# Two units of short matmuls back to back, the long matmuls and weightings behind them

**Profiler page.** The page is one execution under the profiler, slowest core; times in us unless marked ns, Lnnn a source line. Parts: engine busy times, 40 slices in busy tenths (PEclk is TensorE's granted clock), DMA queues, the critical chain, the costliest instruction groups (busy, mean ns, idle before and its releaser), DMA issues. The chain is left out here.

```text
span 3387.2 us, 52835 instructions
## 1 busy us (share of the span) xinstructions
PE 1929.3 (57%) x16662; PEld 1170.2 (35%) x16662; DVE 1917.5 (57%) x9265; ACT 847.3 (25%) x1810; POOL 1021.3 (30%) x1086
## 2 busy tenths in 40 slices
PE   2799999999979999999968798000000000000000
PEld 1477677777745555455544454000000000000000
DVE  7655555555524444011125422168988888889885
ACT  1355555555410000010100101022222222222321
POOL 6000000000000000500000003677777777777751
PEclk8799999999989999999989899555555555555555
DMA  3142424242468885988858267322222222222110
GB/s 104 51 175 116 174 116 174 116 174 116 174 242 282 273 272 176 334 279 271 272 177 288 65 227 270 89 55 54 55 54 55 54 55 54 55 55 54 52 39 14
DMA packets 271036, 484.00 MB, mean 143 GB/s; under 512 B 29120, under 2 KB 239934, under 8 KB 264454
## 3 DMA queue, kind: packets, MB, share of 16 engines
q1 hardware_dynamic: 232310, 409.22, 34.4%
q0 software_dynamic: 34624, 70.83, 8.1%
q10 hardware_dynamic: 3920, 2.03, 0.2%
HBM read 354.49 MB, written 127.54 MB: 142 GB/s over the span
## 5 line engine op out<-in xcount | busy, mean ns | idle before, releaser
L1307 PE MATMUL bank<-l_slot,parts 128*128 128x512 f16 (+1 forms) x4550 | 905.4, 358 | 42.4 <-DMA l_slot<-adj 24.0
L1660 POOL DMA_INDIRECT g_ring<-table,g_source x764 | 725.1, 949 | 262.5 <-issue 243.8
L1307 PEld LDWEIGHTS bank<-l_slot,parts 128*128 128x128 f16 x4550 | 400.4, 99 | 487.9 <-DMA l_slot<-adj 24.5
L802 ACT ACTIVATE b_batch<-bank 128x1000 f16<-128x1000 f32 (+1 forms) x400 | 393.9, 987 | 422.0 <-PE bank L841 422.0
L841 PE MATMUL bank<-b_hot_code_b,b_hot_low_b 64*128 64x125 f16 x3136 | 435.4, 407 | 1.7 <-ACT b_batch L802 1.7
L855 PE MATMUL bank<-b_batch,parts 128*128 128x128 f16 (+1 forms) x6250 | 407.1, 219 | 2.0 <-issue 2.0
L855 PEld LDWEIGHTS bank<-b_batch,parts 128*128 128x128 f16 x6250 | 345.2, 98 | 149.7 <-issue 149.3
L1470 POOL CAST place_i<-place 128x25 int32<-128x25 f32 x1 | 0.2, 207 | 1252.6 <-POOLq L84 1252.6
L1722 ACT ACTIVATE parts<-g_ring,g_c 128x128 f32<-128x128 f32 x764 | 227.4, 386 | 412.0 <-DVE g_c L1880 412.0
L1414 DVE SCALAR_TENSOR_TENSOR l_acc<-bank,rcnt,l_acc 128x128 f32<-128x128 f32 x200 | 56.9, 344 | 424.9 <-PE bank L1318 424.9
L1347 ACT ACTIVATE l_sums<-bank,unscales 128x512 f32<-128x512 f32 (+1 forms) x91 | 57.6, 633 | 949.5 <-PE bank L1307 949.5
(11 more groups left out here) (296 smaller groups left out, 2167.5 us busy)
## 6 DMA issues: line engine op xcount, KB each, us to landing
l_slot<-adj SPq DMA_DIRECT2D x60, 1664.0 KB, 7.2
adj<-b_batch SPq DMA_DIRECT2D x49, 2000.0 KB, 6.9
l_slot<-adj SPq DMA_DIRECT2D x60, 1536.0 KB, 6.8
l_slot<-sum_adj SPq DMA_DIRECT2D x18, 1664.0 KB, 9.0
l_slot<-sum_adj SPq DMA_DIRECT2D x18, 1536.0 KB, 9.4
sum_adj<-b_total SPq DMA_DIRECT2D x49, 400.0 KB, 11.5
g_ring<-table,g_source POOLq DMA_INDIRECT x764, 2.5
l_column<-sum_adj SPq DMA_DIRECT2D x6, 1664.0 KB, 12.3
```

Source lines behind the costliest of these rows:

```text
L802: act.activation(batch[:, e, 0:n, :, at:at + 4], banks[:, area:area + n * 512].rearrange("p (h n c) -> p h c n", h=n, c=P)[:, :, 0:C, :], ...
L1307: one = pe.matmul(bank, now[:, a, part, :], slot[hb % slots][:, 0:n, (a - a0) * NB:(a - a0 + 1) * NB], start=(k == 0 and a == 0 and part = ...
L1660: pool.indirect_dma_start(l.ring[:, k, t, :], None, table, bass.IndirectOffsetOnAxis(l.source[:, k, t:t + 1], 0)) \
```

**Timings so far.**

| | before |
|---|---|
| time, median of 3 runs | 3388.73 us (3387.89 to 3393.3) |
| the profiled execution: its time, its span | 3389.34 us, 3387.2 us |
| TensorE busy over the span | 1929.3 us (57%) |
| short matmuls (L841), whole span | 3136, busy 435.4 us |
| long matmuls (L855), whole span | 6250, busy 407.1 us |
| evictions (L802), whole span | 400, busy 393.9 us |

**Task.**

```python
def _rgcn_conv(h, src, dst, edge_types, W, root, bias):
    seg = dst * R + edge_types                       # R = 5
    sums = jax.ops.segment_sum(h[src], seg, num_segments=N_NODES * R).reshape(N_NODES, R, -1)
    cnt = jax.ops.segment_sum(jnp.ones(...), seg, num_segments=N_NODES * R).reshape(N_NODES, R, 1)
    mean = sums / jnp.maximum(cnt, 1.0)
    return jnp.einsum('nrd,rde->ne', mean, W) + h @ root + bias
```

**Change tried.** TensorE's order in a pass goes by two places at a time: the units of both places stand first, and the long matmuls, the transposition, the root product and the weightings of the two places follow in the order they had. The programs of the other engines are as they were.

```diff
                 def one_pass(t, e):
                     weighs, n = due(t, 2), places(t)
-                    for x in range(n):
+                    for two in range(0, n, 2):
                         if has(t, 0):
-                            count(t, x)
-                        if x and has(t, 1):
-                            aggregate(t - 1, 1 - e, (x - 1) * R * MATMULS // (n - 1), x * R * MATMULS // (n - 1))
-                        if has(t, 2):
-                            if x == turn_at(t)[0]:
-                                turn(t - 2)
-                            if x == turn_at(t)[2]:
-                                root_product(t - 2)
-                        for back, r in weighs.get(x, ()):
-                            weigh(t - back, r, (e + back + r) % 2)
+                            count(t, two)
+                            count(t, two + 1)
+                        for x in (two, two + 1):
+                            if x and has(t, 1):
+                                aggregate(t - 1, 1 - e, (x - 1) * R * MATMULS // (n - 1), x * R * MATMULS // (n - 1))
+                            if has(t, 2):
+                                if x == turn_at(t)[0]:
+                                    turn(t - 2)
+                                if x == turn_at(t)[2]:
+                                    root_product(t - 2)
+                            for back, r in weighs.get(x, ()):
+                                weigh(t - back, r, (e + back + r) % 2)
```

**Outcome.** Change in run time: -1.1%.

The changed kernel takes 3350.73 us (median of 4 runs, 3348.1 to 3353.73) against 3388.31 us before (4 runs): 0.9886 of the time, 95% interval 0.9869 to 0.9904, or 37.6 us less. The profiled execution took 3348.1 us, its span is 3346.0 us.

A forecast was written before the change was run, and what follows sets the result against it. The prediction took TensorE to bound the fused stage, so tighter packing of its stream counts. Joining saves 0.14 us on short matmuls plus 0.11 to 0.15 on long ones; 24 x 7 x 0.27 = 45 us gives 3343 us, between 3328 and 3358.

The forecast's parts named there:

- the switches: Fused stage: changes between short and long matmuls; seven new pairs in each of 24 tiles, 0.25 to 0.29 us a pair.
- TensorE sets the pace of the stage: Fused stage, 250 to 900 us: TensorE busy in every microsecond at clock 1.00, VectorE and ScalarE about half of it.
- nothing new would make it wait: Fused stage: evictions of 1.00 us each fit a pair's period of about 3.9 us; VectorE has slack in every tile.
- The term for the short matmuls: Two lone units of eight short matmuls take 2.08 us, two joined 1.94, so joining saves 0.14 us.
- The term for the long matmuls: Joining two groups of long matmuls saves about 0.11 to 0.15 us more; seventeen take 1.06 us, their weight loads 0.95.
- The rival: Second eviction of each pair holds the next by some 0.3 us: 58 us lost against 45, about 3401 us; slower 0.03.
- The prediction's own argument against it: With a copy of sums, the second eviction ends 3.3 us after its pair's start, before the next pair at about 3.9.

**Why the prediction was right, and both terms of its gain a little too large.**

The kernel took 3350.7 us where 3343 us had been forecast, within 3328 to 3358 us; 37.6 us were gained of an expected 45.

- Main cause. TensorE loses time whenever its stream changes between the short matmuls on 64 rows and the long ones on 128 rows, and in the traces the next group's first weight load then begins only with its first matmul, not during the group before. The change makes 168 such changes there and back fewer, seven in each of 24 tiles, and gains 0.231 us with each, 38.9 us in the stage (33.79 to 32.17 us a tile). That it is the rows, and not the order as such, is shown: with the short matmuls put on 128 rows, four a unit, the old order took 3305.29 us and the joined order 3307.8 us, so that joining gained nothing, and the old order was already 90 us faster than the kernel before (3395.6 us beside it). And one 128-row matmul set into the middle of each joined pair cost 0.47 us a pair, two 64-row ones only their own 0.23 us. The prediction counted the switches rightly but did not say what in a switch costs time. How the 0.231 us divides between the load itself and anything else that TensorE does at a change of rows was not separated.
- That TensorE sets the pace of the stage, and that nothing new would make it wait, was right: from 250 to 850 us it was busy in every microsecond at a granted clock of 1.00, and its waits for evictions were 7.8 us before and after, all outside that stretch.
- The term for the short matmuls was put at 0.14 us a pair, read from the pair that already stood at each handover of tiles. It came out slightly smaller: over the stretch from 250 to 845 us a lone unit takes 1.037 us on average and a joined pair 1.948, so a pair gains 0.126.
- The term for the long matmuls was put at "about 0.11 to 0.15 us more". It came out at the lower end, 0.107: 34 in one run take 2.005 us against 2 x 1.056 for 17 alone, and where a weighting or a transposition stands between the two groups the gain is the same to 0.002 us. The upper figure of 0.15 added a guess to the 0.11 that the weight loads showed. With 0.126 + 0.107 in place of the 0.27 us a pair that was forecast, the sum is 24 x 7 x 0.233 = 39 us, what the stage gained.
- The rival, that the second eviction of each pair would hold up the next pair, did not occur. The prediction's own argument against it, that the second eviction ends before the next pair starts, holds for most pairs, by 0.8 us and more, but not for the first of a tile, whose second eviction ended 0.08 us after the next pair had begun. What saved it there is that a unit needs only the eviction of the unit two before it, so the next pair could start after the first eviction.

The Trainium skill, page "TensorEngine Tiling (Array Packing)", section Tiling Modes, Key Properties, states that a change of tiling mode, not merely of the tile, drains TensorE. The traces fit this, though they do not show a drain as such: the weight loads stand still 0.41 us at each change from 64 to 128 rows, 361 times in the kernel before, and 2 times once both kinds have 128. There and back cost 0.23 us here.

The Trainium skill, page "TensorE: Matmul & The Clock Gate", section Step-by-step: what each phase is for, says that weight loads are pulled ahead of matmuls still in flight where the row groups don't conflict or the load goes to a background buffer. The traces agree here too: with 128 rows throughout, the first load of a group began 0.22 us before its first matmul, and with the change of rows only together with it.

**What to carry to other kernels.**

Where TensorE alternates between matmuls on part of the rows and on all of them, count the changes: each there and back cost 0.23 to 0.24 us here, also where a weighting or a transposition on 128 rows lay between, so group work of one kind as far as the PSUM areas and the evictions allow. Look in the timeline of the weight loads for idle time ahead of each group; where the loads started with the matmul instead of before it, grouping paid 0.23 us a pair, and where they already ran ahead it paid nothing. Price such a gain by the place in the trace where two groups already stand together, and take no more for the other kind than its weight loads show.

**What the runs showed of the hardware that was not expected.**

- The short matmuls don't run at the clock. Sixteen take 2.01 to 2.02 us both in the first tile, where the granted clock was 0.56 in the stretch from 120 to 140 us, and later at 1.00. A matmul of 125 columns takes about 0.225 us on 128 rows (1.81 us for eight) and as long on 64 rows, where two run side by side: in the last tile, which has one half only, a unit of four still takes 1.03 us. Both of their operands are read with a stride of 16 bytes; whether that limits them was not tried.
- The granted clock fell without any idle time of TensorE in the profile. In the joined order with eight short matmuls a unit, each on 128 rows, sixteen of them stand in a row (3.6 us); behind them the long ones mostly ran at half rate, at the level of 1.2 instead of 2.4 GHz, and from 250 to 850 us the mean was 0.78. That kernel took 194 us more than the same one in the old order. With four a unit, eight in a row (1.8 us), the clock stayed at 1.00. In the changed kernel with one 128-row matmul in the middle of each pair, a pair of 2.42 us, it was 0.93.
- With two more 64-row short matmuls in each joined pair, sixteen a tile, the changed kernel took 3455.5 us. TensorE stopped for about 3.5 us every second tile, once in each turn of the loop, which has two tiles in its body. The profile names no releaser, but it shows instructions being transferred: from 250 to 850 us their queue moved 74 packets, 1.21 MB, where the changed kernel and the one with a 128-row matmul in each pair moved none. At the stop that ended at 319.12 us two such packets ran from 314.35 to 317.30. So the longer loop was fetched again in every turn, and the stop is probably the wait for it; no run tested that.
